# Mask rows by four full products, residual through the identity, and a reordered line of attentions and mixtures

**Trace summary.** The page is one execution under the profiler, slowest core; times in us unless marked ns, Lnnn a source line. Parts: engine busy times, 40 slices in busy tenths (PEclk is TensorE's granted clock), DMA queues, the critical chain, the costliest instruction groups (busy, mean ns, idle before and its releaser), DMA issues.

```text
span 89.0 us, 2022 instructions; the slowest of 8 cores (83.9 to 89.0 us)
## 1 busy us (share of the span) xinstructions
PE 80.8 (91%) x827; PEld 53.1 (60%) x827; DVE 35.2 (40%) x125; ACT 32.7 (37%) x74; POOL 17.3 (19%) x58
## 2 busy tenths in 40 slices
PE   4999099999998899999997989999999899989980
PEld 1221037945655556645563868989865477969960
DVE  0042653030122550780032256349166658348051
ACT  1500001300347246014451944816852019834710
POOL 5001940067000410000000030300301470270000
PEclk9999999999999999999999999999999999999999
DMA  1889999300000000000000000000000000000000
GB/s 25 246 152 209 239 224 274 157 0 7 0 0 0 0 0 0 7 0 0 0 0 7 4 4 4 0 0 7 0 0 7 0 0 0 0 7 0 15 0 15
DMA packets 1629, 3.58 MB, mean 40 GB/s; under 512 B 466, under 2 KB 850, under 8 KB 1620
## 3 DMA queue, kind: packets, MB, share of 16 engines
q1 hardware_dynamic: 1472, 3.32, 15.2%
q10 hardware_dynamic: 148, 0.14, 0.9%
HBM read 3.39 MB, written 0.07 MB: 39 GB/s over the span
## 4 chain that ended last, share of the span: by engine, by line
PE 75%; DMA 8%; DVE 6%; POOL 3%; ACT 3%; issue 2%; ACTq 1%; DVEq 0%
PE PS L291 10%; DMA pack_conv<-in_conv_dram 8%; PE PS L368 8%; PE PS L620 6%; PE PS L769 6%; PE PS L344 5%; PE PS L762 4%; PE PS L627 4%; PE PS L389 3%; PE PS L699 3%; PE PS L590 3%; PE PS L744 3%; PE PS L222 2%; DVE conv_w L1022 2%; PE PS L265 1%
## 5 line engine op out<-in xcount | busy, mean ns | idle before, releaser
L233 POOL TENSOR_SCALAR ln_var<-ln_mv 128x1 f32<-128x1 f32 x8 | 1.7, 218 | 46.9 <-DVE ln_mv L228 46.9
L298 ACT ACTIVATE m_hid<-PS 128x512 f32<-128x512 f32 x16 | 8.8, 594 | 4.2 <-PE PS L291 4.2
L222 PE MATMUL PS<-zeros 128*128 128x512 bf16 x22 | 9.0, 504 | 1.3 <-POOL zeros L508 1.3
L291 PE MATMUL PS<-m_xT,wc 64*128 64x128 f32 x128 | 10.0, 285 | 0.0
L368 PE MATMUL PS<-m_hid,w 128*64 128x128 f32 x128 | 8.8, 277 | 0.0
L291 PEld LDWEIGHTS PS<-m_xT,wc 64*128 64x128 f32 x128 | 8.5, 187 | 0.2
L368 PEld LDWEIGHTS PS<-m_hid,w 128*64 128x64 f32 x128 | 7.0, 137 | 0.7 <-DVE m_tmp L378 0.2
L378 DVE SCALAR_TENSOR_TENSOR m_tmp<-PS,pack_late,m_gb 128x128 f32<-128x128 f32 x16 | 4.9, 345 | 5.7 <-PE PS L368 3.0
L222 PEld LDWEIGHTS PS<-zeros 128*128 128x128 bf16 x22 | 2.3, 118 | 5.7 <-issue 4.1
L627 PE MATMUL PS<-pack_attn,pack_late 128*1 128x128 f32 x64 | 5.2, 308 | 0.0
L1080 DVE TENSOR_REDUCE b_turned<-PS 128x4 f32<-128x512 f32 (+1 forms) x4 | 3.6, 954 | 2.9 <-PE PS L726 2.5
(11 more groups left out here) (191 smaller groups left out, 138.7 us busy)
## 6 DMA issues: line engine op xcount, KB each, us to landing
w<-in_w_dram SPq DMA_DIRECT2D x4, 256.0 KB, 9.8
w<-in_w_dram SPq DMA_DIRECT2D x2, 512.0 KB, 11.1
pack_attn<-in_attn_dram SPq DMA_DIRECT2D x1, 387.5 KB, 5.6
Xg<-in_x_dram SPq DMA_DIRECT2D x1, 320.0 KB, 3.6
pack_attn<-in_attn_dram SPq DMA_DIRECT2D x1, 240.0 KB, 8.1
pack_late<-in_late_dram SPq DMA_DIRECT2D x1, 180.0 KB, 10.6
pack_conv<-in_conv_dram ACTq DMA_DIRECT2D x1, 130.0 KB, 6.9
out_dram<-T SPq DMA_DIRECT2D x2, 32.0 KB, 1.5
```

The lines of the kernel that those rows point to most:

```text
L222: pe.matmul(bank(at), zeros[:, 0:128], zeros[:, :], start=True, stop=True, skip_group_check=True)
L291: last = pe.matmul(bank(HID_BANK + 2 * step + r)[:, PX * i:PX * i + PX], wc1[l][half_rows(r), e, 128 * c:128 * c + 128], xpT[half_rows(r), ...
L298: act.activation(hid[:, k, at:at + 2 * CH, :].rearrange("p i x -> p (i x)"), bank(HID_BANK + 2 * step + r), ACT.Gelu)\
```

**Old kernel.**

| what | us |
|---|---|
| three runs, median (lowest, highest) | 90.22 (89.70, 90.66) |
| profiled execution, span of the slowest core (3) | 89.0 |
| spans of all cores | 83.9 to 89.0 |
| busy: TensorE, its weight loads | 80.8, 53.1 |
| busy: VectorE, ScalarE, GpSimd | 35.2, 32.7, 17.3 |

**Reference program.**

```python
x = x + L0_conv(gn(x))        # einsum('bchw,ocr,rhw->bohw', x, mat1 * Alpha, mask), r = 8
x = x + L1_conv(gn(x))        # 1x1 q, k, v, softmax over 256 positions, output projection; all with biases
t = to_tokens(x)              # 256 tokens of 64 channels for each image
t = t + L2_attn(ln(t))        # causal, rotary, 8 query heads of 8 on 4 key heads
t = t + L2_ffn(ln(t))         # 8 experts 64 -> 256 -> 64, GELU, biases, top 2 of softmax
t = t + L3_attn(ln(t))        # causal, one head of 64
t = t + L3_ffn(ln(t))         # 8 experts with own norm gain and shift, top 2
x = from_tokens(t)            # x: (8, 64, 16, 16) fp32; gn has 32 groups of 2 channels
```

**Modification.** Loads: x in two parts (the image first, the residual part later), conv behind them on SyncE's queue, masks as eight rows of a zeroed tile, further packs split. The masks are spread by four products with a selector. The residual goes into the convolution's accumulation through the identity. The norms take their epsilon as a further member of the moments. Layer 2's and 3's expert biases are transposed once and written to row 0 by DMA. The denominators of attention 2 come from ones beside the values. Maxima and gates are turned by transposes. The order on every engine is new.

```diff
+            sp.dma_start(Xg[:, :], a["x"][:, 0:HW]).then_inc(ld.x, 16)
+            sp.wait_ge(s.sel_zero, 1)
+            sp.dma_start(sel[0:E, :], a["sel"][0:E, :]).then_inc(load["sel"], 16)
+            sp.dma_start(packs["conv"][:, :], a["conv"]).then_inc(load["conv"], 16)
+            sp.dma_start(packs["ident"][:, :], a["ident"]).then_inc(load["ident"], 16)
+            sp.dma_start(Xh[:, :], a["x"][:, 2 * HW:2 * HW + PX]).then_inc(ld.xh, 16)
...
+            for r in range(2):
+                sp.dma_start(wc1[0][C * r:C * r + 1, :, :], b1T[E * r:E * r + E, :])\
+                    .then_inc(ld.b1[0], 16)
...
-            for i in range(2):
-                for r in range(2):
-                    last = pe.matmul(bank(1 + i)[half_rows(r), :], ones[C * r:C * r + 1, :],
-                                     part("mask", "mask")[C * r:C * r + 1, 512 * i:512 * i + 512], start=True, stop=True)
-                last.then_inc(s.mask_ps, 1)
+            for j in range(NJ):
+                pe.matmul(bank(MASK_BANKS[j])[:, 0:HW], sel[:, 128 * j:128 * j + 128], mask_rows[:, :], start=True, stop=True).then_inc(s.mask_ps, 1)
             keep_warm(pe, 0, WARM["masks"])
+            pe.matmul(bank(4)[:, 0:PX], ident, Xh[:, :], start=True, stop=False, skip_group_check=True)
...
-                dve.tensor_scalar(conv_w[:, :, :], conv_a[:, :, :], rstd0[:, 0:1], None, ALU.mult).then_inc(s.conv_w, 1)
+            for j in range(NJ):
+                act.activation(conv_w[:, j, :], part("conv", "m1")[:, C * j:C * j + C], ACT.Copy, scale=conv_g[:, j:j + 1]).then_inc(s.conv_w, 1)
...
-            dve.tensor_tensor(X1[:, :], bank(4)[:, 0:PX], Xg[:, 2 * HW:], ALU.add).then_inc(s.x1, 1)
+            dve.bn_stats(stats1[:, :], bank(4)[:, 0:PX]).then_inc(s.gn2_st, 1)
...
-            def first_biases(l, e):
-                to, _ = w1_at(l, e)
-                for c in range(CH):
-                    for r in range(2):
-                        col = CH * (EP * r + e) + c
-                        last = pe.matmul(to[C * r:C * r + 1, PX * c:PX * c + PX], part("late", ("b1_2", "b1_3")[l])[:, col:col + 1], ident,
-                                         start=False, stop=True, skip_group_check=True)
+                pe.transpose(bank(1)[0:2 * E * CH, C:C + PX], packs["bias"][:, at:at + 2 * E * CH], ident)
...
-            def sums(r, g):
-                return ones2[:, r, :]
+                dve.stream_shuffle(den2[:, h, :], bank(O_BANK)[:, 0:PX], DEN_OF).then_inc(b.den, 1)
...
-                    last = pe.matmul(to[:, PX * r:PX * r + PX],
-                                     turned[:, h, NKV * r + 2 * i:NKV * r + 2 * i + 2, :].rearrange("p g d -> p (g d)"), ident,
-                                     start=True, stop=True)
+                    last = pe.transpose(bank((4, 0)[h])[:, (HW, 0)[h] + PX * r:(HW, 0)[h] + PX * r + PX],
+                                        turned[:, h, NKV * r:NKV * r + NKV, :].rearrange("p g d -> p (g d)"), ident)
...
+        def mix_spread(gp, k):
+            gp.wait_ge(m.gate, k + 1)
+            gp.tensor_copy(spread[:, k, :, :], gate[:, k, :].unsqueeze(2).to_broadcast([128, E, C])).then_inc(m.spread, 1)
...
-                for i in range(2):
-                    last = pe.matmul(bank(ROUTE_BANK)[half_rows(i), PX * p:PX * p + PX],
-                                     gate[:, k, 2 * p + i:2 * p + i + 1].to_broadcast([128, C]), ident, start=True, stop=True)
+                last = pe.transpose(bank(ROUTE_BANK)[:, PX * p:PX * p + PX], spread[:, k, 2 * p:2 * p + 2, :].rearrange("p e c -> p (e c)"), ident)
...
+            keep_warm(pe, 0, WARM["group"])
+            keep_warm(pe, 0, 1)
+            first_query()
+            keep_warm(pe, 5, 1)
+            first_keys()
+            bias_products()
+            first_v()
+            first_scores()
+            centred_weights()
+            first_base()
+            first_weights(0, 0)
+            first_weights(0, 1)
+            first_turned(0)
...
+            with_maxima(0)
+            turned_masks(0)
+            turned_scores(0)
+            with_maxima(1)
+            valued(0, 0)
+            turned_masks(1)
+            turned_scores(1)
```

More of the change, by code:

```diff
@@ L275, in mix_logits, with mix_hidden @@
                       start=True, stop=True).then_inc(m.lg, 1)
-        def mix_hidden(pe, k, step):
+        def mix_hidden(pe, k, step, part):
             l = k // HALF
[L280 to L288, removed]
+            if part == 0:
+                pe.wait_ge(m.xpT, k + 1)
+                if step == 0 and k % HALF == 0:
+                    pe.wait_ge(s.w1[l], 2)
+                    pe.wait_ge(ld.b1[l], 32)
+                if k:
+                    pe.wait_ge(m.hid, 4 * (k - 1) + 2 * step + 2)
+                elif step == 1:
+                    pe.wait_ge(s.w1[1], 2)
+            for i in range(CH * part, CH * part + CH):
                 e, c = 2 * step + i // CH, i % CH
@@ L471, in third_residual @@
                                      op0=ALU.mult, op1=ALU.add).then_inc(g3.t, 1)
+        W1_BANKS = ((1, 7), (4, 5))
         def w1_at(l, e):
[L476 to L481, removed]
+            return bank(W1_BANKS[l][e // 2])[:, HID * (e % 2):HID * (e % 2) + HID], e % 2 == 0
+        WARM = {"start": 6, "masks": 3, "convolution": (1, 1, 1), "convolved": 1, "group": 5}
+        MASK_BANKS = (1, 2, 3, 5)
+        FILLS = 15
         block = nc.Block()
@@ L517, in _ @@
[L517 to L524, removed]
@@ L533, in _ @@
-            gp.wait_ge(s.fills, FILLS - 2)
+            for t, value in ((nhalf, -0.5), (warm, 0.0), (stats0, 0.0), (eps_row, 0.0), (st, 0.0), (V2, 0.0), (turned, 0.0)):
+                gp.memset(t.ap(), value).then_inc(s.fills, 1)
+            gp.wait_ge(s.fills, 7)
+            gp.memset(stats0[:, 4, 2:3], 2 * HW * GN_EPS).then_inc(s.fills, 1)
+            gp.memset(eps_row[:, 0, 0, 2:3], 2 * HW * GN_EPS).then_inc(s.fills, 1)
+            gp.memset(st[:, 0:3, :, 3 * TUPLE - 1:], C * LN_EPS).then_inc(s.fills, 1)
@@ new lines, in _ @@
+            gp.tensor_tensor(rstd0[:, :], mv0[:, 1:2], nhalf[:, 0:1], ALU.pow).then_inc(s.gn1_rstd, 1)
+            gp.wait_ge(load["conv"], 16)
+            gp.wait_ge(s.gn1_rstd, 1)
+            gp.tensor_scalar(conv_g[:, :], part("conv", "alpha"), rstd0[:, 0:1], None, ALU.mult).then_inc(s.conv_g, 1)
+            gp.wait_ge(load["front"], 16)
+            sign = part("front", "signs")
+            for i, factor in ((0, 1.0), (1, -1.0)):
+                gp.tensor_scalar(by_side[:, :, i:i + 1].rearrange("p k i -> p (k i)"), sign[:, 0:2], factor, 1.0, ALU.mult, ALU.add).then_inc(s.sides, 1)
@@ L612, in _ @@
-            last.then_inc(s.wc_ps, 1)
+            pe.wait_ge(s.ones, 1)
+            pe.wait_ge(s.fills, FILLS)
+            pe.matmul(bank(5)[:, 0:MEMBERS * 2 * TUPLE], ones[0:1, :], eps_row[0:1, :, :, :].rearrange("p m t k -> p (m t k)"),
+                      start=True, stop=False, skip_group_check=True)
+            keep_warm(pe, 0, WARM["convolved"])
+            pe.wait_ge(load["attn1v"], 16)
+            pe.matmul(bank(7)[:, 0:C], part("attn1v", "wv1")[0:C, :], part("attn1v", "wo1")[0:C, 0:C], start=True, stop=True).then_inc(s.wvo_ps, 1)
@@ new lines, in causal_mask, with first_query @@
+            def causal_mask(to, mask):
+                pe.matmul(to, ident16[:, :], mask[:, :].unsqueeze(1).to_broadcast([128, PAR, 128]), start=True, stop=False,
+                          skip_group_check=True)
+            def first_query():
+                pe.wait_ge(s.xn1, 1)
+                pe.wait_ge(load["attn1"], 16)
+                for h in range(HALF):
+                    last = pe.matmul(bank(0)[half_rows(h), 0:PX], part("attn1", "wq1")[half_rows(h), :], xn1[half_rows(h), :], start=True, stop=True)
+                last.then_inc(g1.q_ps, 1)
@@ new lines, in first_keys, with first_scores @@
+            def first_keys():
+                pe.wait_ge(s.xn1, 1)
+                for h in range(HALF):
+                    pe.matmul(bank(2 + h)[:, 0:PX], part("attn1", "wk1")[half_rows(h), :], xn1[half_rows(h), :], start=True, stop=True)\
+                        .then_inc(g1.k_ps, 1)
+            def first_scores():
+                pe.wait_ge(g1.k, HALF)
+                pe.wait_ge(g1.q, 1)
+                for h in range(HALF):
+                    last = pe.matmul(bank(2 + h)[:, 0:HW], a1.q[half_rows(h), :], a1.k[half_rows(h), :], start=True, stop=True)
+                last.then_inc(g1.s_ps, 1)
@@ new lines, in bias_products @@
+            def bias_products():
+                pe.wait_ge(load["bias"], 16)
+                pe.wait_ge(load["ident"], 16)
+                pe.wait_ge(s.cent, 2)
+                at = columns("bias", "b1_2").start
+                pe.transpose(bank(1)[0:2 * E * CH, C:C + PX], packs["bias"][:, at:at + 2 * E * CH], ident)
+                at = columns("bias", "wg2").start
```

(143 more changed lines are left out.)

669 lines of the change are left out of this document (320 added, 349 removed).

**Estimate beforehand.** Until the first query, loads and then a four-engine chain were taken to bound the kernel; behind it, up to the mixtures, nearly only TensorE. Sum: 90.2 - 9.8 - 6.7 + 3.5 = 77.2 us, range 73 to 82.

**Outcome.** The kernel now needs 15.3% less time.

| what | before | after |
|---|---|---|
| median of four runs each, us | 90.19 | 76.36 (76.27 to 77.00) |
| ratio, 95% interval | | 0.847 (0.841 to 0.853) |
| slowest core's span in the profiled execution, us | 89.0 (core 3) | 74.5 (core 1; this execution took 76.31) |
| spans of all cores, us | 83.9 to 89.0 | 71.8 to 74.5 |

The kernel is 15.3% faster. Executions in which the cores of one die fell behind those of the other, or which took over 1.5% longer than the fastest of the same kernel, are left out wherever times are compared.

A forecast was written before the change was run, and what follows sets the result against it.

The forecast's parts named there:

- one for one: From the first query of attention 1 to the mixtures: TensorE products taken out shorten the end almost by their own time.
- Terms taken out: TensorE products removed up to the mixtures, less 2.7 us for 20 transposes that replace some: net 9.8 us saved.
- The bias columns: Expert-bias products (L627), 4.3% of the span, become a transpose and DMA writes: 3.8 us saved.
- The denominators: Half of L769 in attention 2 goes, as denominators come out of the value products: 2.4 us saved.
- The gates: The 64 gate products (L344), 4.0 us, are replaced by 16 transposes; six transposes had taken 0.8 us.
- The maxima's products: The 16 products of the maxima (L744), 2.3 us, are replaced by 4 transposes.
- Front: Up to the first query: it starts at 13.0 us, 8.5 us earlier, 6.7 us without bias products already counted.
- the convolution near 7 us: Convolution starts near 7 us instead of 11.17, through an earlier conv load, smaller x and four small ScalarE scaling copies.
- Given back behind the query: Centred weights and first expert products move behind the query; holes take part of them, 1.5 us remain as cost.
- Given back for attention 2's undivided maxima: Reductions over 2048 elements take about 2.4 us; TensorE fills most of it, 1.5 us show as cost.
- Gate spread: Spreading the gates on GpSimd costs 0.5 us.
- The slower way out: Longer serial stretches idle TensorE until its clock falls and later fp32 products stretch: about 92 us; chance of slower 0.02.

**Why the prediction was right, and where its steps missed.**

It said 77.2 us with a range of 73 to 82, and the kernel took 76.36. The direction and the sum held; several steps behind it did not, and their errors partly cancelled. By stretches of the slowest core's span, which fell by 14.5 us (the time by 13.8): up to the queries of attention 2 the forecast came to 7.0 us less and 6.6 were measured; from there to the mixtures 4.7 and 7.6; from the mixtures to the end about 1.3 and 0.3. That the total came within 0.8 us is in part luck.

**What bounds the kernel: right in the main, not one for one.** TensorE's busy time fell by 14.8 us and the slowest core's span by 14.5. Most of it lies in one place: from the queries of attention 2 to the mixtures the slowest core took 21.6 us before and 14.0 after. From the mixtures to the end it was 36.3 and 36.0. But where single parts were tried alone, TensorE's saved time came back in part only: 1.2 of 2.4 us for the denominators, 0.8 of 1.7 for the gates.

**Main cause.** Fewer and better packed products in attention 2, 7.6 of the 14.5 us. By the two chains the value and denominator products fell from 4.9 to 1.7 us, the turned scores from 3.9 to 1.8, the maxima's from 2.3 to 0.4, the bias columns' 2.0 and about 1 us each of masks and of expert weights went; some 4 us of VectorE, ScalarE and GpSimd came onto the chain in their place. Three of these parts were run alone and read in this stretch: the turned scores back in pairs of row groups cost 2.1 us, the denominators out of the value products gave 1.4, and leaving out the bias columns gave 1.9. The undivided maxima, the moved expert weights and the new order were not run alone.

**Second cause, not in the sum: TensorE's level.** The prediction spoke of the clock only as a way to end slower. Two cores of the kernel before, with the same work, spent 15.8 and 19.9 us between the convolution and attention 2, because one ran at the upper level (2.4 GHz) from about 14 us and the other at the lower (1.2 GHz) until about 23. In the changed kernel all cores are up when the convolution runs, so about 4.1 of the 14.5 us come from there. That number is read from two cores of one kernel; no run isolates the share in the change. Two runs bear on what the new front does: with the four full mask products cut to the eight rows that hold data the convolution ran in part at the lower level again on all eight cores, and the changed kernel took 78.6 us. And with five more filling products alone in the kernel before (88.54 and 89.66 us), the two cores whose hole ahead of the convolution was really filled rose during the convolution, kept the upper level up to attention 2 and took 14.9 and 15.1 us for that stretch. The other six had a hole of 2.0 to 3.2 us left and lost the level behind it.

**Terms taken out (9.8 us): sizes of rows, not all of them earned.** The bias columns were put at 3.8 us. Without them the kernel before took 86.85 us in the one execution that can be compared, 3.1 less. The denominators were put at 2.4 us; alone they gave 1.2 (ratio 0.985, 0.977 to 0.993), since TensorE then waits for ScalarE's exponentials. The gates were put at 1.4 us net; put back alone they cost 0.8. The maxima's products were put at 1.8 us net and went from 2.3 to 0.4 on the chain, as forecast.

**Front (6.7 us): the step that failed is the convolution near 7 us.** It started at 10.2, and the query came at 15.7 us instead of 13.0. The front was taken for a wait for loads and then for several engines; in the kernel before that ended at 11.17 us, and all 10.3 us from there to the query were TensorE's products, most of them at the lower level. In the changed kernel the masks' own products took 3.75 us of the chain from 4.78 us on, at the lower level (634 ns each on this core), and 1.28 us of filling products follow. On cores 4 and 6, where the masks ran at the upper level (379 ns), the convolution did start at 7.8 and 7.5 us and the query at 13.3 and 13.0. So the estimate holds for the upper level, and the level was what it left out.

**Given back behind the query (1.5 us for centred weights and first expert products): hidden by the level.** With them added, the stretch from the query to the queries of attention 2 took 8.8 us, where the slowest core of the kernel before took 9.7 us, at first at the lower level, and core 1, at the upper, 8.6. The missed level made the query 2.7 us late against the forecast and this stretch 2.4 us shorter; the two nearly cancel.

**Given back for attention 2's undivided maxima (1.5 us): only one side of the regrouping counted.** The reduction over 2048 elements took 2.29 us as estimated, and ScalarE's exponential did come onto the chain. But the prediction missed that pairs of row groups use half of the array: four products of 32 rows took 0.63 us of the chain in pairs and eight took 0.69 in fours. With the pairs put back alone, this stretch took 2.1 us more on cores that kept the level, and the kernel's time was 8.9 us longer (85.24), most of it because other cores lost the level.

**Gate spread (0.5 us).** It took 0.61 us on GpSimd in each of four passes. What it costs by itself was not measured; with the transposes it is inside the 0.8 us above.

**The slower way out** (the clock falls in a longer serial stretch) did not happen in the changed kernel. A fall in attention 2 is real: with the pairs put back four cores ran at the lower level from about 33 to 46 us. That idle time alone brought it on isn't shown, as the cores that kept the level had idled as long (0.48 and 0.75 us).

**What to carry to other kernels.**

Before any sum of products is turned into time, compare the durations of the same product on several cores and in several stages; a factor of 1.5 between equal instructions shows TensorE's level, and the slowest core pays for it. Size filling products for the case in which the level is up: six of them took 2.74 us at the lower level and 1.47 at the upper, and left a hole of 2 us or more there. In this kernel products of 32 rows were best issued for all four row groups with nothing of 128 rows between them.

**What the runs showed of the hardware.**

- The granted clock read 1.00 on core 3 of the kernel before while its products took 391 ns, and 1.00 on core 1 where they took 268. It read 0.50 on two other cores in the same stretch.
- TensorE's level can fall while it is busy. With mask products over eight rows it fell at about 8 us on a core that was busy from 5 to 14 us; with 128 rows, nearly the same duration of one (379 against 374 ns) and a longer hole ahead of them (1.21 against 0.93 us) it held.
- Mask products over 128 rows, 120 of them zeros, took as long as those over 8 (631 to 634 and 626 to 629 ns at the lower level), and the kernel was 2.2 us faster with them.
- The same two idle times of 0.48 and 0.75 us in attention 2 stood ahead of a fall on four cores, and the four others had them and kept the level.
